# Windowed attention: the output projection in front of the exact scores in the TensorE order

## The chip, the core and the metric

The kernel runs on one core of one Trainium2 chip. The metric is the device time of one execution in microseconds (us); less is better. The engines are named as the profile names them: PE (TensorE, matmul; PEld is its weight load), DVE (VectorE), ACT (ScalarE), POOL (GpSimd) and SP (SyncE, which issues the transfers).

## What is computed

The input x is (2, 96, 256, 256). Two layers are run. The first holds the stage of this case, an attention over overlapping 16x16 windows, and then an MLP with a 5x5 depthwise convolution; the second is a clustering block. Before the attention, x is group-normalised and each pixel is layer-normalised over its 96 channels. The attention, cut to its core:

```python
q = (y @ wq).reshape(b * n, 256, 4, 16).transpose(0, 2, 1, 3)
k = (y @ wk).reshape(b * n, 256, 4, 16).transpose(0, 2, 1, 3)
v = (y @ wv).reshape(b * n, 256, 4, 24).transpose(0, 2, 1, 3)
scores = jnp.einsum('bhnd,bhmd->bhnm', q, k) / jnp.sqrt(jnp.float32(16))
attn = jax.nn.softmax(scores, axis=-1)
out = jnp.einsum('bhnm,bhmd->bhnd', attn, v)
tok = out @ wproj + tok          # added back at the window's place, overlaps shared
```

There are 19 x 19 windows for each of the two images, with a step of 14 pixels.

## The kernel before

The program is a sequence of stages, each a block in which every engine has its own list of instructions, ordered among each other by semaphores alone. `attention` is one of them. It walks 38 bands (19 rows of windows for each of 2 images), each of 19 windows, so 722 windows (`NW`), with 256 tokens (`TOK`) and 4 heads a window.

The windows go through a software pipeline that is written out by hand. In iteration n of the loop that each engine has, TensorE issues, in this order:

- `scores_for_max(n, 0)`: bf16 scores of heads 0 and 1 of window n, for their row maxima alone (L677, PSUM banks 0 and 1);
- in some iterations a chunk of the query and key projection for the next band, `queries_and_keys` (L662);
- `scores(n - 1)`: the exact fp32 scores of the window before, all four heads (L689, banks 2 to 5), 8 matmuls that the trace counts as 16 passes;
- `projection(n - 5)`: the output projection of the window five back (L712);
- `scores_for_max(n, 1)`: heads 2 and 3 (L677, banks 0 and 1 again);
- `attended(n - 2)`: exponentials times values (L700);
- `values(n - 1)` (L707);
- `maxima(n)`: turns the maxima into rows (L719).

`chunk_at(n)` says where a chunk stands: in windows 5 to 12 of every band but the last, 8 x 37 = 296 iterations.

PSUM bank 7 (`lin_ps`) takes the results of three of these groups in turn: the chunk, the projection and the values. `lin_free(v, i, m)` stands in front of each and waits until ScalarE has copied the earlier results away: v copies of values (`v_out`), i of chunks (`qk_out`), m of projections (`pr_out`). For `projection(n - 5)` in iteration n these are the copy of values(n - 2), the chunks so far, and the projection before it. For `values(n - 1)` they are the values before it, the chunks, and the copy of projection(n - 5) of the same iteration. `projection` also waits for `ot_done`, the turned output of DVE.

ScalarE's order in iteration n is: the copy of the chunk if there is one (L613), the exponential of heads 0 and 1 of window n-1 (L626), the copy of projection(n - 5) (L632), the exponential of heads 2 and 3 (L626), and the copy of values(n - 1) (L619). Each exponential waits for all of `scores(n - 1)`.

VectorE's order is: `maxima(n, 0)` (L753, a reduction over banks 0 and 1), `turn(n - 3)` (L760), `maxima(n, 1)` (L753), `denominators` (L764), `turn_back(n - 4)` (L770), and `queries_less_maxima(n)` (L777), which makes `qaug`, the input of `scores(n)`. The second `scores_for_max` waits for the first reduction; `maxima` on TensorE waits for the second.

GpSimd scales the output by the denominators (L559), adds the projected window to the band's rows (L572, which waits for `pr_out`) and turns the next band's input. SP moves rows and spreads the heads of each chunk.

Of the kernel before, what the change touches and what calls it, by code (L numbers as in the profile page):

```python
# [370 lines left out]
def attention(nc, x, yln, x2, xs, vdr, tdr, t, batches=B, bands=NWIN):  # L371
# [3 lines left out]
    NW = NB * NWIN  # L375
    YP = 8
    CK = W * PS // YP
    with ExitStack() as ctx:
# [44 lines left out]
        def where(m):  # L423
            return m // NWIN, m % NWIN
# [4 lines left out]
        def tokens(w, first=0, count=TOK):  # L429
            return slice(PS * at(w) + first, PS * at(w) + first + count)  # L430
# [25 lines left out]
        def chunk_at(n):  # L456

            nb, w = where(n)
            return (nb + 1, w - 5) if n < NW and nb + 1 < NB and 5 <= w < 5 + YP else None
# [189 lines left out]
        @block.tensor  # L649
        def _(pe):  # L650
            def lin_free(v, i, m):

                if v > 0:
                    pe.wait_ge(v_out, v)
                if i > 0:
                    pe.wait_ge(qk_out, i)
                if m > 0:
                    pe.wait_ge(pr_out, m)

            def queries_and_keys(n, c):  # L660
                pe.wait_ge(y_turned, YP * n + c + 1)
                pe.matmul(lin_ps, t["wqk"][:], y[:, n % 2, CK * c:CK * c + CK], start=True, stop=True).then_inc(qk_done, 1)  # L662

            def scores_for_max(m, p):
                n, w = where(m)
                if p == 0:
                    if m:
                        pe.wait_ge(max_done, 2 * m)
                    if w == 0:
                        for i in range(2):  # L670
                            pe.wait_ge(spread[i], 16 * TRANSFERS * (YP // 4) * (n + 1))
                else:
                    pe.wait_ge(max_done, 2 * m + 1)
                for j in range(2):
                    for g in range(2):
                        rows = slice(32 * (2 * p + g), 32 * (2 * p + g) + 32)
                        i = pe.matmul(psum[:, g, TOK * j:TOK * j + TOK], q_upper[rows, n % 2, tokens(w, 128 * j, 128)],  # L677
                                      k_upper[rows, n % 2, tokens(w)], start=True, stop=True)
                i.then_inc(s1_done, 1)

            def scores(m):
                n, w = where(m)
                pe.wait_ge(qaug_done, m + 1)
                if m:
                    pe.wait_ge(exp_done, 2 * m)
                for j in range(2):
                    for h in range(HEADS):
                        rows = slice(32 * h, 32 * h + 32)
                        i = pe.matmul(psum[:, 2 + h, TOK * j:TOK * j + TOK], k[rows, n % 2, tokens(w, 128 * j, 128)],  # L689
                                      qaug[rows, m % 2, :], start=True, stop=True)  # L690
                i.then_inc(s2_done, 1)

            def attended(m):
                pe.wait_ge(exp_done, 2 * m + 2)
                pe.wait_ge(v_out, m + 1)
                if m:
                    pe.wait_ge(turned_done, m)
                for z in range(2):
                    for h in range(HEADS):
                        i = pe.matmul(pv_ps[32 * h:32 * h + VC, 0:TOK], vaug[:, m % 2, z, h, :], E[:, m % 2, h, z * TOK:(z + 1) * TOK],  # L700
                                      start=(z == 0), stop=(z == 1))
                i.then_inc(pv_done, 1)

            def values(m):
                n, w = where(m)
                for j in range(2):
                    i = pe.matmul(lin_ps[:, j * C:(j + 1) * C], y[0:C, n % 2, tokens(w, 128 * j, 128)], t["wv"][:], start=True, stop=True)  # L707
                i.then_inc(v_done, 1)

            def projection(m):  # L710
                pe.wait_ge(ot_done, m + 1)
                pe.matmul(lin_ps[0:C, 0:TOK], t["wproj_heads"][:], ot[:, m % 2, :], start=True, stop=True).then_inc(proj_done, 1)  # L712

            def maxima(m):
                pe.wait_ge(max_done, 2 * m + 2)
                if m:
                    pe.wait_ge(qaug_done, m)
                for j in range(2):
                    i = pe.matmul(t_ps[:, 128 * j:128 * j + 128], mz[:, m % 2, j, :], t["neg_eye"][:], start=True, stop=True)  # L719
                i.then_inc(t_done, 1)  # L720

            pe.wait_ge(filled, 6)
            for c in range(YP):
                lin_free(0, c, 0)
                queries_and_keys(0, c)
            chunks = YP
            for n in range(NW + 5):
                if n < NW:
                    scores_for_max(n, 0)
                if chunk_at(n):  # L730
                    lin_free(n - 1, 0, n - 5)
                    queries_and_keys(*chunk_at(n))
                    chunks += 1
                if 0 <= n - 1 < NW:
                    scores(n - 1)
                if n >= 5:
                    lin_free(min(n - 1, NW), chunks, n - 5)
                    projection(n - 5)
                if n < NW:
                    scores_for_max(n, 1)  # L740
                if 0 <= n - 2 < NW:
                    attended(n - 2)
                if 0 <= n - 1 < NW:
                    lin_free(n - 1, chunks, n - 4)
                    values(n - 1)
                if n < NW:
                    maxima(n)
# [1288 lines left out]
```

## Time and profile before

| | |
|---|---|
| time, median of 3 runs | 7228.42 us (7219.73 to 7231.93) |
| span of the profiled execution | 7234.2 us |
| PE busy in the span | 6229.6 us (86%) |
| DVE busy | 4977.8 us (69%) |
| ACT busy | 3555.8 us (49%) |
| POOL busy | 2561.1 us (35%) |
| mean granted clock of TensorE | 0.941 |

The profiled execution lies 5.8 us, or 0.08%, above the median of the timed runs. The attention takes 3.4 ms of the span, from 684 to 4090 us; before it stand the normalisations and behind it the MLP, the convolution and the clustering. In a timeline row the first number is the start, in us from the start of the span, the second the length; equal instructions that stand together are merged into one row with their count, and a bracket tells how long the engine idled before and what ended that. PE's ends are modelled, so distances between starts are safer than ends.

### The profile page before, as it was taken

What the parts mean: (1) busy time and instruction counts of PE and PEld (TensorE: products, weight loads), DVE (VectorE), ACT (ScalarE), POOL (GpSimd) and SP (SyncE); (2) the same over time, 40 slices, a digit from 0 to 9 for tenths busy, and PEclk for the clock granted to TensorE, in tenths of its full rate; (3) what the DMA queues carried; (4) which work ended last, traced back from release to release, by engine and by line L of the source; (5) the groups of instructions that cost most, each with busy time, mean ns of one, the idle gap of its engine ahead of it and who ended that gap; (6) DMA issues with size and microseconds to landing.
All of it is one profiled execution on the core that took longest, in us unless ns stands there. A gap on an engine that the chain in (4) does not pass through costs nothing. (4 is left out here: it accounts for less than half of the span.)

```text
span 7234.2 us, 138671 instructions
## 1 busy us (share of the span) xinstructions
PE 6229.6 (86%) x52604; PEld 3161.5 (44%) x52604; DVE 4977.8 (69%) x7538; ACT 3555.8 (49%) x5600; POOL 2561.1 (35%) x3401
## 2 busy tenths in 40 slices
PE   0885999999999999999999689979999566588885
PEld 0332555555554544555555333335555011076662
DVE  6785777777777777777777555548888445556664
ACT  0553666666666666666666356654444111143340
POOL 0443555555555555555555466630000000000000
PEclk9997999999999999999999899999999788789985
DMA  7785454554554444444544378879897999736666
GB/s 304 194 244 152 90 115 113 113 113 112 113 113 92 110 111 112 113 112 114 116 112 103 86 235 237 238 247 355 342 346 279 284 306 311 226 95 191 185 190 180
DMA packets 461711, 1303.16 MB, mean 180 GB/s; under 512 B 158148, under 2 KB 163268, under 8 KB 416964
## 3 DMA queue, kind: packets, MB, share of 16 engines
q1 hardware_dynamic: 400564, 1141.10, 56.2%
q10 hardware_dynamic: 53328, 102.85, 4.8%
q0 software_dynamic: 7168, 50.34, 2.0%
q8 instruction: 432, 7.08, 0.4%
q14 instruction: 219, 1.79, 0.1%
HBM read 731.14 MB, written 508.40 MB: 171 GB/s over the span
## 5 line engine op out<-in xcount | busy, mean ns | idle before, releaser
L753 DVE TENSOR_REDUCE at_mz<-at_ps 128x4 bf16<-128x1024 f32 x1444 | 1774.5, 1229 | 792.1 <-PE at_ps L677 791.5
L626 ACT ACTIVATE at_E<-at_ps 128x1024 f32<-128x1024 f32 x1444 | 1500.7, 1040 | 801.7 <-PE at_ps L689 801.7
L689 PE MATMUL at_ps<-at_qaug,at_k 32*128 32x256 f32 x11552 | 835.2, 403 | 79.2 <-DVE at_qaug L777 78.0
L700 PE MATMUL at_ps<-at_E,at_vaug 128*32 128x256 f32 x11552 | 776.9, 386 | 1.9 <-issue 1.9
L1216 PE MATMUL cv_ps<-cv_yin,cv_band 128*128 128x384 f32 x2304 | 746.0, 486 | 27.5 <-DMA cv_yin<-y_mlp 27.5
L1236 DVE TENSOR_TENSOR cv_yin<-cv_gl,cv_yin 64x384 f32<-64x384 f32 x1152 | 637.5, 553 | 151.3 <-ACT cv_gl L1227 143.5
L689 PEld LDWEIGHTS at_ps<-at_qaug,at_k 32*128 32x128 f32 x11552 | 525.4, 185 | 443.9 <-issue 226.0
L555 POOL TENSOR_TENSOR at_share<-at_rden,t_share 128x8 f32<-128x8 f32 x722 | 146.9, 204 | 1444.7 <-DVE at_rden L764 1444.6
L677 PE MATMUL at_ps<-at_k,at_q 32*128 32x256 bf16 x5776 | 580.7, 277 | 9.5 <-DMA at_k<-at_packed 7.4
L1216 PEld LDWEIGHTS cv_ps<-cv_yin,cv_band 128*128 128x128 f32 x2304 | 436.4, 189 | 337.4 <-DMA cv_yin<-y_mlp 28.4
L1227 ACT ACTIVATE cv_gl<-cv_ps,cv_bias 128x384 f32<-128x384 f32 x576 | 334.4, 581 | 438.4 <-PE cv_ps L1216 438.4
L1498 POOL MEMSET cs_eps<- 96x1 f32 x1 | 0.1, 95 | 1500.9 <-POOLq L1246 1500.9
L707 PEld LDWEIGHTS at_ps<-t_wv,at_y 96*128 96x128 f32 x2888 | 378.0, 190 | 301.2 <-issue 301.2
L707 PE MATMUL at_ps<-t_wv,at_y 96*128 96x96 f32 x2888 | 496.7, 295 | 2.5 <-issue 2.4
L572 POOL TENSOR_TENSOR at_acc<-at_prs,at_acc 96x256 f32<-96x256 f32 x722 | 495.1, 686 | 3.1 <-ACT at_prs L632 3.1
L712 PE MATMUL at_ps<-at_ot,t_wproj_heads 128*96 128x256 f32 x1444 | 487.4, 419 | 2.2 <-ACT at_prs L632 1.8
L559 POOL TENSOR_TENSOR at_on<-at_turned,at_share 128x256 f32<-128x256 f32 x722 | 444.1, 615 | 104.4 <-DVE at_ot L770 1.3
L1754 PE MATMUL cl_ps<-c_rhs,cl_xu 97*128 97x208 f32 x2048 | 445.4, 375 | 40.1 <-DMA cl_xu<-x 33.6
L1364 DVE SCALAR_TENSOR_TENSOR f_xa<-f_ps,f_b,f_xa 128x256 f32<-128x256 f32 x384 | 227.0, 667 | 345.7 <-PE f_ps L1347 344.9
L1754 PEld LDWEIGHTS cl_ps<-c_rhs,cl_xu 97*128 97x128 f32 x2048 | 395.1, 210 | 109.8 <-issue 67.3
L1344 PE MATMUL f_ps<-f_sa,f_wa 128*32 128x512 f32 (+1 forms) x1728 | 236.3, 619 | 239.9 <-DMA f_sbb<-s_mlp 238.3
L632 ACT ACTIVATE at_prs<-at_ps 96x256 f32<-96x256 f32 x722 | 426.9, 591 | 3.9 <-PE at_ps L712 3.6
(210 smaller groups left out, 9384.4 us busy)
## 6 DMA issues: line engine op xcount, KB each, us to landing
cv_yin<-y_mlp SPq DMA_DIRECT2D x48, 2340.0 KB, 14.7
s_mlp<-cv_yin SPq DMA_DIRECT2D x48, 2340.0 KB, 8.3
at_rows_in<-y_attention SPq DMA_DIRECT2D x38, 1536.0 KB, 14.4
gn_xin<-in_x SPq DMA_DIRECT2D x16, 3072.0 KB, 23.2
ln_xin<-in_x SPq DMA_DIRECT2D x192, 256.0 KB, 7.6
y_attention<-ln_xin SPq DMA_DIRECT2D x192, 256.0 KB, 3.8
cl_xu<-x SPq DMA_DIRECT2D x128, 384.0 KB, 3.8
cl_xv<-x SPq DMA_DIRECT2D x64, 768.0 KB, 6.4
```

The lines of the kernel that those rows point to most:

```text
L559: pool.tensor_tensor(on[:, s, :].rearrange("p (a d) -> p a d", d=VC), turned[:, s, :].rearrange("p (a d) -> p a d", d=VC), share[:, s, :]. ...
L572: pool.tensor_tensor(a, prs[:, m % 2, :].rearrange("p (r c) -> p r c", c=PS), a, ALU.add).then_inc(added, 1)
L626: act.activation(E[:, m % 2, 2 * p:2 * p + 2, :], psum[:, 2 + 2 * p:4 + 2 * p, :], ACT.Exp).then_inc(exp_done, 1)
L677: i = pe.matmul(psum[:, g, TOK * j:TOK * j + TOK], q_upper[rows, n % 2, tokens(w, 128 * j, 128)], k_upper[rows, n % 2, tokens(w)], start=T ...
L689: i = pe.matmul(psum[:, 2 + h, TOK * j:TOK * j + TOK], k[rows, n % 2, tokens(w, 128 * j, 128)], qaug[rows, m % 2, :], start=True, stop=True)
L700: i = pe.matmul(pv_ps[32 * h:32 * h + VC, 0:TOK], vaug[:, m % 2, z, h, :], E[:, m % 2, h, z * TOK:(z + 1) * TOK], start=(z == 0), stop=(z ...
L707: i = pe.matmul(lin_ps[:, j * C:(j + 1) * C], y[0:C, n % 2, tokens(w, 128 * j, 128)], t["wv"][:], start=True, stop=True)
L712: pe.matmul(lin_ps[0:C, 0:TOK], t["wproj_heads"][:], ot[:, m % 2, :], start=True, stop=True).then_inc(proj_done, 1)
L753: dve.tensor_reduce(mz[:, m % 2].rearrange("p j (h c) -> p h j c", c=32)[:, 2 * p:2 * p + 2, :, DQ], psum[:, 0:2, :].rearrange("p h (j n) ...
L1216: m = pe.matmul(psum[:, n % NB, 0:3 * RUN], band[:, s, c, a, :], yin[:, s, c, 3 * u:3 * u + 3, GAP * a:GAP * a + RUN], start=(a == 0), sto ...
L1236: i = dve.tensor_tensor(yc, gl[half_rows(f), n % NG, :].rearrange("p (t n) -> p t n", n=RUN), yc, ALU.add)
L1754: m = pe.matmul(psum[:, 2 * half + g // 2, 256 * (g % 2):256 * (g % 2) + NFC], xu[:, n % XS, 128 * tile:128 * tile + 128], t["rhs"][:, f * ...
```

## The change

In iterations that have no chunk, and from n = 5 on, the wait `lin_free` and `projection(n - 5)` are issued in front of `scores(n - 1)` and no longer behind it. In iterations with a chunk the order stays: chunk, scores, projection. No instruction is added or removed, and the order of ScalarE, VectorE, GpSimd and SP is untouched.

```diff
@@ -731,9 +731,13 @@
                     lin_free(n - 1, 0, n - 5)
                     queries_and_keys(*chunk_at(n))
                     chunks += 1
+                first = n >= 5 and not chunk_at(n)
+                if first:
+                    lin_free(min(n - 1, NW), chunks, n - 5)
+                    projection(n - 5)
                 if 0 <= n - 1 < NW:
                     scores(n - 1)
-                if n >= 5:
+                if n >= 5 and not first:
                     lin_free(min(n - 1, NW), chunks, n - 5)
                     projection(n - 5)
                 if n < NW:
```

## Rows read from the trace of the kernel before

**Rows 1.** Busy time and granted clock of two stretches (window, its length, engines, clock, DMA).

```profile
core 0: us, PE busy (x) PEld busy (x) DVE busy (x) ACT busy (x) POOL busy (x), PEclk, DMA share, GB/s
1500.00:2000.00 500.00, 489.07 (x5194) 251.57 (x5194) 378.84 (x638) 314.41 (x473) 289.41 (x456) 1.00 0.48 109
4300.00:4400.00 100.00, 82.89 (x508) 33.29 (x512) 46.44 (x29) 54.01 (x73) 52.74 (x28) 0.91 0.86 256
```

**Rows 2.** Timeline, one iteration without a chunk: start us, length us, engine, line, operation, wait.

```profile
2004.00 1.15 PE L689 MATMUL at_ps<-at_qaug,at_k 32*128 32x256 f32 x16 [0.18 <-DVE at_qaug L777]
...
2005.07 0.67 PE L712 MATMUL at_ps<-at_ot,t_wproj_heads 128*96 128x256 f32 x2
...
2005.21 1.02 ACT L626 ACTIVATE at_E<-at_ps 128x1024 f32<-128x1024 f32 x1 [1.48 <-PE at_ps L689]
...
2005.68 0.40 PE L677 MATMUL at_ps<-at_k,at_q 32*128 32x256 bf16 x4
...
2006.12 1.23 DVE L753 TENSOR_REDUCE at_mz<-at_ps 128x4 bf16<-128x1024 f32 x1 [0.68 <-PE at_ps L677]
...
2006.13 0.59 ACT L632 ACTIVATE at_prs<-at_ps 96x256 f32<-96x256 f32 x1
...
2006.51 1.06 ACT L626 ACTIVATE at_E<-at_ps 128x1024 f32<-128x1024 f32 x1
...
2007.01 0.69 PE L707 MATMUL at_ps<-t_wv,at_y 96*128 96x96 f32 x4
...
2007.53 0.28 PE L719 MATMUL at_ps<-t_neg_eye,at_mz 128*128 128x128 bf16 x2
...
2007.73 0.33 ACT L619 ACTIVATE at_vaug<-at_ps 128x192 f32<-128x192 f32 x1 [0.16 <-PE at_ps L707]
...
2007.74 0.40 PE L677 MATMUL at_ps<-at_k,at_q 32*128 32x256 bf16 x4
...
2007.84 0.42 DVE L777 TENSOR_TENSOR at_qaug<-at_ps,at_q 128x256 f32<-128x256 f32 x1
...
2008.32 1.15 PE L689 MATMUL at_ps<-at_qaug,at_k 32*128 32x256 f32 x16 [0.18 <-DVE at_qaug L777]
```

**Rows 3.** Waits of TensorE over the run: waited for, us in total, times, longest.

```profile
PE at_ps L689 <- DVE at_qaug L777: 78.0, 420, 0.5
```

**Rows 4.** Timeline, the beginning of an iteration with a chunk.

```profile
1957.70 0.33 ACT L619 ACTIVATE at_vaug<-at_ps 128x192 f32<-128x192 f32 x1
...
1957.70 0.40 PE L677 MATMUL at_ps<-at_k,at_q 32*128 32x256 bf16 x4
...
1958.08 1.12 PE L662 MATMUL at_ps<-at_y,t_wqk 97*128 97x512 f32 x2
...
1959.13 1.15 PE L689 MATMUL at_ps<-at_qaug,at_k 32*128 32x256 f32 x16
```

**Rows 5.** Timeline, the last iteration that has scores and the one behind it.

```profile
4080.35 1.15 PE L689 MATMUL at_ps<-at_qaug,at_k 32*128 32x256 f32 x16 [0.52 <-DVE at_qaug L777]
...
4081.56 1.02 ACT L626 ACTIVATE at_E<-at_ps 128x1024 f32<-128x1024 f32 x1 [1.48 <-PE at_ps L689]
...
4082.03 1.07 PE L700 MATMUL at_ps<-at_E,at_vaug 128*32 128x256 f32 x16
...
4082.48 0.59 ACT L632 ACTIVATE at_prs<-at_ps 96x256 f32<-96x256 f32 x1
...
4083.18 0.52 PEld L707 LDWEIGHTS at_ps<-t_wv,at_y 96*128 96x128 f32 x4 [0.57 <-issue]
...
4083.91 0.33 ACT L619 ACTIVATE at_vaug<-at_ps 128x192 f32<-128x192 f32 x1
...
4084.29 0.67 PE L712 MATMUL at_ps<-at_ot,t_wproj_heads 128*96 128x256 f32 x2 [0.42 <-ACT at_vaug L619]
...
4084.89 1.07 PE L700 MATMUL at_ps<-at_E,at_vaug 128*32 128x256 f32 x16
```

**Rows 6.** Timeline, an early iteration that has no projection.

```profile
699.79 2.09 PE L689 MATMUL at_ps<-at_qaug,at_k 32*128 32x256 f32 x16
...
701.67 0.64 PE L677 MATMUL at_ps<-at_k,at_q 32*128 32x256 bf16 x4
```

## The prediction

> **What bounds the kernel now.** I read the page first for the stages, then the busy time of a stretch inside the attention, then the timeline of single iterations, and last the waits. In the attention PE is busy for 489 of 500 us and its clock is granted in full [rows 1], while the other engines have a fifth or more of idle time. That looks like a stage bound by PE, but the timeline of one iteration without a chunk shows a ring over PE and DVE. Take the start of the exact scores (L689) as S. The projection starts at S+1.07, the second bf16 scores at S+1.68, their reduction on DVE (L753) at S+2.12; its end at S+3.35 is just ahead of the turning matmuls L719 at S+3.53, these lead to L777 on DVE at S+3.84, and that releases the next exact scores at S+4.32 [rows 2]. So an iteration takes 4.33 us (two decimals round), and PE idles 0.18 us at the exact scores, 420 times in all [rows 3]. The chain of waits for the whole span ends in the last stage and says nothing here.
>
> ScalarE isn't on that ring, and what matters is how near it runs to it. The first exponential starts at S+1.21, L632 at S+2.13 and ends at S+2.72. The values (L707), which may not start before that end, start at S+3.01: 0.29 us of slack. The copy of the values (L619) starts at S+3.73 and ends at S+4.06. The projection, which may not start before that end, comes at S'+1.07 = S+5.40: more than a microsecond of slack [rows 2].
>
> **The change part by part.** It touches each iteration without a chunk whose number is 5 or more and that has scores. Scores stand in iterations 1 to 722, chunks in 296 of these, the first of them in 5 to 12, so 722 - 4 - 296 = 422 iterations are touched. This fits the 420 waits for L777 [rows 3]. The four iterations at the very end have no scores, and nothing moves there.
>
> What is taken away: the projection leaves the stretch between the exact scores and the second bf16 scores. In the iteration with no projection the second bf16 scores follow the exact ones after 1.88 us, where the group of exact scores is 2.09 us long, at half the clock [rows 6]; the same share of 1.15 us is 1.03 us. So they come 1.03 to 1.08 us behind S, where they came at 1.68. The reductions, the turning matmuls and L777 move up with them by 0.6 us, and the wait for L777 goes.
>
> What takes its place is two waits on ScalarE, each for PSUM bank 7, because ScalarE's work stays tied to the exact scores, which now stand behind the projection.
>
> First, the values wait for L632. PE would reach them 1.33 us behind the second bf16 scores [rows 2], at S+2.36 to S+2.41. But L632 still ends at S+2.72. The wait is visible once in the trace of before: in the last iteration with scores, where the second bf16 scores are missing, L632 starts 2.13 us behind S and ends at S+2.72, and the weight load of the values comes at S+2.83, although the group before it (L700) started at S+1.68 and ends, as modelled, at S+2.75, and a group starts some 0.08 us ahead of such an end (as L712 behind L689) [rows 5, 2]; without a wait it would have been S+2.67. I take 2.83 with its 0.11 us from the end to the release. The lower bound of that edge is 0.05 us, the distance from the end of L619 to the chunk that waits for it [rows 4]. Behind this wait stand the turning matmuls and the next bf16 scores on PE, and L777 waits for those.
>
> Second, the projection waits for L619. That copy starts 0.73 us behind the values [rows 5], at S+3.56 (by its own queue, L632 + 0.38 and an exponential of 1.06 us with their usual overlap of 0.1, it could start at S+3.5 [rows 2], so the values decide). It ends at S+3.89, and the projection starts 0.05 us later, at S+3.94: this too stands in the tail [rows 5]. The PE route to the same point is as long: values at S+2.83, next bf16 scores 0.73 later, and 0.38 us until a group of another shape can start behind them [rows 2, 4], together S+3.94. Behind the waiting projection stand the exact scores, and behind those both exponentials on ACT and, over the second bf16 scores, the reduction on DVE.
>
> The projection costs 0.60 us from its start to the start of what follows, whether L677 or L700 follows [rows 2, 5]. So the next exact scores start at S+4.54. They need L777: turning matmuls 0.52 behind the values, L777 0.31 later, end at S+4.08. That is 0.46 us early, so the old ring really is off the path. The other inputs are there too. The reduction of window n's second half ends at about S+2.75, the turning matmuls come no earlier than S+3.24. The two bf16 groups share banks 0 and 1: the first reduction of the next window starts behind L777, at about S+4.1, and ends at S+5.3; the second bf16 scores come at S'+1.03 = S+5.57.
>
> The sum, by the kind of iteration. From one without a chunk to the next: 4.54 for 4.33, +0.21, 385 times. From one with a chunk to one without: the values come as before at S+3.01, L619 ends at S+4.07, the projection starts at S+4.12, the exact scores at S+4.72, +0.39, 37 times. From one without to one with a chunk: the chunk now starts at S+3.94 and not at S+4.12, and the exact scores come 1.05 us behind it [rows 4] in both cases, -0.18, 36 times. Chunk to chunk: no change. 385 x 0.21 + 37 x 0.39 - 36 x 0.18 = 80.9 + 14.4 - 6.5 = 88.8 us. Nothing else moves: no transfer is issued anew or passed, SP's and POOL's lists are the same. POOL's addition L572 waits for L632, which ends at S+2.72, but in POOL's queue it stands behind L559, and that needs denominators which DVE makes behind the second reduction, so no earlier than S+2.75. The other stages cost nothing, since each begins after the attention has ended.
>
> On the profiled execution this gives 7234.2 + 88.8 = 7323.0 us; its span is 5.8 us above the median of the runs, so the median becomes 7228.4 + 88.8 = 7317 us.
>
> The clock: with the change PE idles some 0.4 us in front of the values in each 4.54 us, where the stretch now has it nearly without a gap and at full clock. A stretch behind the attention with PE busy for 83 of 100 us has a mean granted clock of 0.91 [rows 1], so part of it ran at 1.2 in place of 2.4 GHz. But the tail, with 0.42 us idle in front of its projection, keeps the durations of full clock (0.67 and 1.07 us) [rows 5]. I take no loss. The Trainium skill (TensorE: Matmul & The Clock Gate, A second HAM failure mode: psum-queue depth-cycling) reports a kernel whose short pauses between groups of matmuls made the clock swing between its two levels; by that rule part of the iterations would run slowly, which is the third rival.
>
> **The rivals.** Faster: the projection fills the pause at the exact scores, and nothing new binds. This would be so if the values could start as soon as PE is there. An iteration is then 1.03 to 1.08 + 1.33 + 0.73 + 0.38 + 0.60 = 4.07 to 4.12 us, 0.21 to 0.26 us less than now, 422 times: 7118 to 7140 us. For it speaks that L632 has 0.29 us of slack now. Against it: the slack turns at once into a wait when the second bf16 scores move up by more than 0.29 us, and they move by 0.6. It decides only if L632's end comes 0.3 us sooner than in every row.
>
> No change: the projection is cheaper in its new place. If the exact scores could follow it by 0.38 us, the gap behind a group of bf16 scores, and not by 0.60, the ring would be 4.32 us and the time 7228. Against it, the 0.60 stands in front of two different groups.
>
> Slower still, by the clock: in half-clock iterations the exact scores take 2.09 in place of 1.15 us [rows 2, 6], and the values and the projection on the new ring stretch likewise, 2.4 us of PE work by a factor 1.8, about +2 us an iteration. With one in ten of the 422 in that state it is 42 x 2 = 84 us more: 7400 us.
>
> That the change doesn't do what it says can be excluded: the condition is a constant of each iteration, and the two waits in front of the projection name copies that are issued ahead of it.
>
> **How the numbers follow.** Two waits in a ring: 0.87, predicted 7317. Faster: 0.05. No change: 0.04. Clock: 0.04. The range of the likeliest case: with the shorter edge of 0.05 us behind L632 the ring is 0.06 us shorter, 25 us in all, 7292; an edge or a group 0.1 us longer than in the rows gives 42 us more, 7359. I take 7290 to 7360, which leaves out the other cases. A measurement here tells 0.2%, some 14 us, from no change. Faster by over that 0.05, within it 0.04, slower 0.91.
>
> **What the profile after would show.** The exact scores at a distance of 4.54 us in iterations without a chunk and 5.17 between two with one; no wait of L689 for L777; PE idle before the values, released by L632, and before the projection, released by L619; the second bf16 scores at S+1.03 to 1.08; the granted clock of the attention still at 1.00. A distance near 4.1 would show the first rival, one at 4.33 the second, and a clock under 0.98 there the third. The prediction falls if the values don't wait for L632.

## The result and the profile after

The changed kernel takes 7316.41 us (median of 4 runs, 7297.62 to 7319.35) where the kernel before takes 7226.08 us in the same comparison (7219.73 to 7231.93). The ratio is 1.0113, with a 95% interval of 1.0097 to 1.0130: slower by 1.1%, clear of the noise. The medians lie 90 us apart; the ratio, which is estimated from all runs of both kernels, stands for 82 us. The forecast was 7317 us.

The page of the changed kernel: span, busy times, and two groups (busy us and mean ns | idle time before them and what ended it).

```profile
span 7315.0 us, 138671 instructions
...
PE 6184.9 (85%) x52604; PEld 3191.1 (44%) x52604; DVE 4978.3 (68%) x7538; ACT 3546.2 (48%) x5600; POOL 2561.9 (35%) x3401
...
L626 ACT ACTIVATE at_E<-at_ps 128x1024 f32<-128x1024 f32 x1444 | 1498.9, 1038 | 968.5 <-PE at_ps L689 968.5
...
L689 PE MATMUL at_ps<-at_qaug,at_k 32*128 32x256 f32 x11552 | 834.7, 402 | 1.9 <-issue 1.8
```

TensorE is busy for 45 us less than before while the span is 80.8 us longer. One pass of the exact scores takes 402 ns as before (403), so it isn't the instructions that have become dearer; the engine idles more. The exact scores (L689) hardly wait any more (1.9 us in all); before, they waited 78 us for L777 [rows 3]. In their place the values (L707) wait 204.7 us for L632, and the exponentials (L626) wait 968.5 us for the exact scores, where that was 801.7 us. The waits by pair (us in total, times, longest) show both new ones, each about as often as there are touched iterations (422):

```profile
PE at_ps L707 <- ACT at_prs L632: 204.7, 419, 0.7
...
PEld at_ps L712 <- ACT at_vaug L619: 111.7, 422, 0.6
```

The timeline of one such iteration (L757 and L781 are L753 and L777 of before, four lines further down):

```profile
2039.33 1.15 PE L689 MATMUL at_ps<-at_qaug,at_k 32*128 32x256 f32 x16
...
2040.31 0.39 PE L677 MATMUL at_ps<-at_k,at_q 32*128 32x256 bf16 x4
...
2040.54 1.02 ACT L626 ACTIVATE at_E<-at_ps 128x1024 f32<-128x1024 f32 x1 [1.87 <-PE at_ps L689]
...
2041.46 0.58 ACT L632 ACTIVATE at_prs<-at_ps 96x256 f32<-96x256 f32 x1
...
2042.16 0.52 PEld L707 LDWEIGHTS at_ps<-t_wv,at_y 96*128 96x128 f32 x4 [0.94 <-issue]
...
2042.88 0.33 ACT L619 ACTIVATE at_vaug<-at_ps 128x192 f32<-128x192 f32 x1
...
2042.89 0.40 PE L677 MATMUL at_ps<-at_k,at_q 32*128 32x256 bf16 x4
...
2043.00 0.42 DVE L781 TENSOR_TENSOR at_qaug<-at_ps,at_q 128x256 f32<-128x256 f32 x1 [0.61 <-PE at_ps L719]
...
2043.27 0.67 PE L712 MATMUL at_ps<-at_ot,t_wproj_heads 128*96 128x256 f32 x2
...
2043.87 1.15 PE L689 MATMUL at_ps<-at_qaug,at_k 32*128 32x256 f32 x16
```

With S = 2039.33: second bf16 scores S+0.98, exponential S+1.21, L632 S+2.13, weight load of the values S+2.83, their copy S+3.55, projection S+3.94, next exact scores S+4.54. L781 ends at S+4.09, 0.45 us before its result is needed: the ring of before is off the path [rows 2].

ScalarE's first exponentials give the distances at the edges of a chunk stretch, since they follow the exact scores by 1.21 us in 712 of the 722 windows:

```profile
1117.94 1.02 ACT L626 ACTIVATE at_E<-at_ps 128x1024 f32<-128x1024 f32 x1 [0.51 <-PE at_ps L689]
...
1122.66 1.02 ACT L626 ACTIVATE at_E<-at_ps 128x1024 f32<-128x1024 f32 x1 [1.87 <-PE at_ps L689]
...
1168.07 1.02 ACT L626 ACTIVATE at_E<-at_ps 128x1024 f32<-128x1024 f32 x1 [1.87 <-PE at_ps L689]
...
1173.06 1.02 ACT L626 ACTIVATE at_E<-at_ps 128x1024 f32<-128x1024 f32 x1 [0.51 <-PE at_ps L689]
```

From an iteration with a chunk to one without it is 4.72 us, between two without 4.54, from one without to one with 4.99. Over the whole attention, its first three steps left out, the medians are 4.54 (385 steps), 4.72 (37), 4.99 (37) and 5.17 (259 between chunks); before they were 4.33, 4.33, 5.17 and 5.17.

The busy time of the stretch of [rows 1] that lies in the attention:

```profile
core 0: us, PE busy (x) PEld busy (x) DVE busy (x) ACT busy (x) POOL busy (x), PEclk, DMA share, GB/s
1500.00:2000.00 500.00, 469.19 (x5092) 250.91 (x5091) 372.28 (x626) 303.86 (x458) 275.06 (x441) 1.00 0.47 108
```

The clock stayed at 1.00 with 20 us less of PE work in 500 us.

### The profile page after: what moved, and what is told of

It reads as the page before. It is cut to its first block and busy times, and to the rows that moved or that the text cites. A ratio compares the mean times of both kernels' runs of the same rounds, so it can differ in the third digit from the quotient of the medians.

```text
span 7315.0 us, 138671 instructions
## 1 busy us (share of the span) xinstructions
PE 6184.9 (85%) x52604; PEld 3191.1 (44%) x52604; DVE 4978.3 (68%) x7538; ACT 3546.2 (48%) x5600; POOL 2561.9 (35%) x3401
## 5 line engine op out<-in xcount | busy, mean ns | idle before, releaser
L757 DVE TENSOR_REDUCE at_mz<-at_ps 128x4 bf16<-128x1024 f32 x1444 | 1774.2, 1229 | 657.4 <-PE at_ps L677 656.8
L626 ACT ACTIVATE at_E<-at_ps 128x1024 f32<-128x1024 f32 x1444 | 1498.9, 1038 | 968.5 <-PE at_ps L689 968.5
L689 PE MATMUL at_ps<-at_qaug,at_k 32*128 32x256 f32 x11552 | 834.7, 402 | 1.9 <-issue 1.8
L689 PEld LDWEIGHTS at_ps<-at_qaug,at_k 32*128 32x128 f32 x11552 | 525.4, 185 | 397.2 <-issue 378.8
L707 PE MATMUL at_ps<-t_wv,at_y 96*128 96x96 f32 x2888 | 485.0, 291 | 204.7 <-ACT at_prs L632 204.7
L707 PEld LDWEIGHTS at_ps<-t_wv,at_y 96*128 96x128 f32 x2888 | 378.2, 191 | 522.5 <-issue 522.4
L781 DVE TENSOR_TENSOR at_qaug<-at_ps,at_q 128x256 f32<-128x256 f32 x722 | 306.3, 424 | 287.3 <-PE at_ps L719 264.8
```

The lines of the kernel that those rows point to most:

```text
L626: act.activation(E[:, m % 2, 2 * p:2 * p + 2, :], psum[:, 2 + 2 * p:4 + 2 * p, :], ACT.Exp).then_inc(exp_done, 1)
L757: dve.tensor_reduce(mz[:, m % 2].rearrange("p j (h c) -> p h j c", c=32)[:, 2 * p:2 * p + 2, :, DQ], psum[:, 0:2, :].rearrange("p h (j n) ...
```

## The experiments

The comparisons below stand beside runs of the kernel before on the same chip, whose medians were 7236 to 7241 us; so the ratios, not the microseconds, are set against each other. A difference that is given beside a ratio is worked out from it. Distances are medians over the attention.

**The copy of the projection first.** TensorE's order is that of the changed kernel; only ScalarE's order differs.

```diff
             for n in range(NW + 5):
                 if chunk_at(n):
                     queries_and_keys(*chunk_at(n))
+                first = n >= 5 and not chunk_at(n)
+                if first:
+                    projected(n - 5)
                 if 0 <= n - 1 < NW:
                     exponential(n - 1, 0)
-                if n >= 5:
+                if n >= 5 and not first:
                     projected(n - 5)
```

> The changed kernel, with ScalarE's copy of the projection (L632) in front of the first exponential in the same iterations in which the projection stands in front of the exact scores. Theory (the loss is the wait of the values for L632, which stood behind an exponential that needs the exact scores): the copy now falls into ScalarE's idle time before the exponentials. With S the start of the exact scores: exponentials at S+1.21 and S+2.13, second bf16 scores S+0.98, values S+2.31 without a wait, their copy at S+3.09 to S+3.42, projection S+3.47, next exact scores S+4.07. From one iteration without a chunk to the next 4.07 us (4.54 in the changed kernel, 4.33 before), from one with a chunk to one without 4.72, the other way 4.52 (before 5.17). Sum against before: 385 x -0.26 + 37 x 0.39 - 36 x 0.65 = -109 us, some 7117 us. Rival (TensorE's own order costs more, for instance the exact scores behind a group of another shape): the order of TensorE is that of the changed kernel, so the distance stays at 4.5 us and the time near 7316 us.

Measured: 7123.5 us, ratio 0.9854 (0.9830 to 0.9877), some 105 us less than before. The distance between iterations without a chunk is 4.03 us; at the edges 4.72 and 4.48. The timeline, with the exact scores now L692, the values L710 and the projection L715:

```profile
2047.93 1.15 PE L692 MATMUL at_ps<-at_qaug,at_k 32*128 32x256 f32 x16
...
2048.04 0.60 ACT L632 ACTIVATE at_prs<-at_ps 96x256 f32<-96x256 f32 x1 [0.76 <-PE at_ps L715]
...
2049.15 1.94 ACT L626 ACTIVATE at_E<-at_ps 128x1024 f32<-128x1024 f32 x2 [0.50 <-PE at_ps L692]
...
2050.24 0.69 PE L710 MATMUL at_ps<-t_wv,at_y 96*128 96x96 f32 x4
...
2050.97 0.34 ACT L619 ACTIVATE at_vaug<-at_ps 128x192 f32<-128x192 f32 x1
...
2051.36 0.67 PE L715 MATMUL at_ps<-at_ot,t_wproj_heads 128*96 128x256 f32 x2
...
2051.96 1.15 PE L692 MATMUL at_ps<-at_qaug,at_k 32*128 32x256 f32 x16
```

L632 starts at S+0.11, in ScalarE's idle time, and ends long before the values. These start at S+2.31 with no wait. I had expected 4.07, with the copy L619 behind the exponential at S+3.09; it starts at S+3.04, 0.73 us behind the values, as in the rows of before [rows 5]. The rival, by which TensorE's own order costs the time, is refuted: that order is unchanged and the loss has become a gain. This version is faster than both kernels.

**The copy of the projection last.** The opposite move.

```diff
                 if 0 <= n - 1 < NW:
                     exponential(n - 1, 0)
-                if n >= 5:
+                if n >= 5 and not first:
                     projected(n - 5)
                 if 0 <= n - 1 < NW:
                     exponential(n - 1, 1)
+                if first:
+                    projected(n - 5)
+                if 0 <= n - 1 < NW:
                     values(n - 1)
```

> The changed kernel, with ScalarE's copy L632 behind the second exponential in the iterations without a chunk, the opposite move of the run that put it first. Theory (the values wait for L632): the copy starts at S+3.08 and ends at S+3.67, the values come at S+3.78, their copy ends at S+4.84, the projection starts at S+4.89 and the next exact scores at S+5.49: 1.16 us more than before the change in 385 steps, 0.77 more in 36, 0.39 in 37, together +489 us, some 7715 us. Rival (TensorE's own order costs): L632 has no part in it, the time stays near 7316 us.

Measured: 7829.8 us, ratio 1.0814 (1.0792 to 1.0835), some 589 us more. The undisturbed distance is 5.46 us for the 5.49 that were expected, so the mechanism and its size hold. The total is 100 us above the 489 that were expected, and the starts and lengths of the exact scores (here L693) show where that comes from:

```profile
2025.53 1.15 PE L693 MATMUL at_ps<-at_qaug,at_k 32*128 32x256 f32 x16
...
2030.99 1.81 PE L693 MATMUL at_ps<-at_qaug,at_k 32*128 32x256 f32 x16
...
2037.09 1.15 PE L693 MATMUL at_ps<-at_qaug,at_k 32*128 32x256 f32 x16
```

One step of 5.46 us, then one of 6.10 us that begins with exact scores of 1.81 us in place of 1.15. The column behind POOL's in the following row, a stretch of 500 us, is the granted clock: 0.95, where the kernel before has 0.99 in the same stretch.

```profile
2500.00:3000.00 500.00, 436.01 (x4430) 229.16 (x4428) 323.39 (x545) 270.62 (x402) 229.86 (x369) 0.95 0.42 93
```

TensorE idles 1.4 us in front of the values in each touched iteration here, and its clock stands at the lower level for part of the time: 188 of 718 distances are longer than the undisturbed one of their kind by over 0.08 us, 143 us in all, and each of the 188 overlaps with a stretch at the lower level. In the kernel before such long distances take 17 us. This is the clock rival of the prediction. It came, but only at a pause three times that of the changed kernel.

**The wait alone.** `lin_free` in front of the exact scores, the projection behind them.

```diff
                 if first:
                     lin_free(min(n - 1, NW), chunks, n - 5)
-                    projection(n - 5)
                 if 0 <= n - 1 < NW:
                     scores(n - 1)
-                if n >= 5 and not first:
+                if first:
+                    projection(n - 5)
+                elif n >= 5:
```

> The wait for the copies (lin_free) alone stands in front of the exact scores, the projection stays behind them as before the change. Theory: the copy of the values ends at S+4.06, the exact scores come at S+4.32 for L777 anyway, so the wait costs nothing: distance 4.33 us, time as before the change (7226 us, within 10). Rival (it is the wait in front of the exact scores that costs, whatever stands behind it): slower, up to the 7316 us of the change.

Measured: 7338.0 us, ratio 1.0145 (1.0120 to 1.0171). My theory missed here. The timeline:

```profile
2041.04 0.33 ACT L619 ACTIVATE at_vaug<-at_ps 128x192 f32<-128x192 f32 x1 [0.17 <-PE at_ps L707]
...
2041.15 0.42 DVE L782 TENSOR_TENSOR at_qaug<-at_ps,at_q 128x256 f32<-128x256 f32 x1
...
2041.80 0.77 PEld L689 LDWEIGHTS at_ps<-at_qaug,at_k 32*128 32x128 f32 x16 [0.65 <-ACT at_vaug L619]
...
2041.84 1.15 PE L689 MATMUL at_ps<-at_qaug,at_k 32*128 32x256 f32 x16 [0.39 <-DVE at_qaug L782]
...
2046.36 1.15 PE L689 MATMUL at_ps<-at_qaug,at_k 32*128 32x256 f32 x16 [0.39 <-DVE at_qaug L782]
```

L619 ends at 2041.37, L782 (L777 of before) at 2041.57, and the weight load of the exact scores comes at 2041.80: 0.23 us behind the later of the two, where it was 0.06 before [rows 2]. The distance is 4.53 us, which is 0.20 x 422 = 84 of the 105 us that the ratio stands for; in the profile the attention grew by 90 us and the stages behind it by 15, for which the edit has no part. So three waits in a row cost 0.20 us though each is fulfilled before L782 ends. It looked as if this could be the cause of the change's own loss, since it also moves these waits. Four runs took it apart.

**One wait, and two, in front of the exact scores.** In each the projection with its `lin_free` stays behind the scores, as before the change; the lines below stand under `if first:`, with `first` as in the change (cut here).

```diff
 # one wait, on ScalarE's copy of the values
+                    pe.wait_ge(v_out, min(n - 1, NW))
 # one wait, long fulfilled
+                    pe.wait_ge(qk_out, chunks)
 # two waits, long fulfilled
+                    pe.wait_ge(qk_out, chunks)
+                    pe.wait_ge(pr_out, max(n - 5, 1))
```

> Of the three waits of lin_free only that for the copy of the values (v_out) stands in front of the exact scores, the full lin_free and the projection stand behind them as before the change. With all three in front, the exact scores came every 4.53 us instead of 4.33, 0.23 us behind the end of L777 where it is 0.06 before. Theory N (it is the number of waits in a row on TensorE behind the one that blocks: five there, three here): distance 4.33 us, time as before, 7226 to 7236 us. Theory B (it is the blocking wait on ScalarE in front, whatever the number): distance 4.53, some 90 us slower.

> The two other waits of lin_free (qk_out and pr_out, both long fulfilled) stand in front of the exact scores, that for v_out doesn't; the rest as before the change. Theory N (number of waits in a row: four here): as they are fulfilled they pass while the bf16 scores are still being issued; at most 0.1 us of the 0.2 shows, distance 4.33 to 4.43. Theory B (the blocking wait in front costs): 4.33 us, time as before.

> One fulfilled wait (qk_out) in front of the exact scores where the earlier run had two (qk_out and pr_out: 4.53 us), the projection behind the scores, the rest as before the change. Theory F with a fixed price for each: half of the 0.20 us, distance 4.43 us, some 42 us more than before. Rival (a threshold, as by a short queue of waits that two of lin_free and two of the scores overfill and three don't): 4.33 to 4.38 us, at most 20 us more.

Measured: ratios 1.0060 (1.0038 to 1.0081), 1.0133 (1.0116 to 1.0150) and 1.0055 (1.0037 to 1.0074); distances 4.37, 4.53 and 4.37 us. The exact scores with the one wait for v_out, two in a row:

```profile
2041.58 1.15 PE L689 MATMUL at_ps<-at_qaug,at_k 32*128 32x256 f32 x16 [0.23 <-issue]
...
2045.95 1.15 PE L689 MATMUL at_ps<-at_qaug,at_k 32*128 32x256 f32 x16 [0.23 <-issue]
```

And with the two fulfilled waits, behind L781 (L777 of before):

```profile
1210.20 0.43 DVE L781 TENSOR_TENSOR at_qaug<-at_ps,at_q 128x256 f32<-128x256 f32 x1
...
1210.86 0.77 PEld L689 LDWEIGHTS at_ps<-at_qaug,at_k 32*128 32x128 f32 x16 [0.65 <-issue]
```

L781 ends at 1210.63 and the weight load comes at 1210.86, the same 0.23 us as with three waits. Theory B, that the wait for ScalarE costs, is refuted: without it the price is the same. Theory N missed as well, with 4.33 us for one wait and at most 4.43 for the two. A fixed price for each wait is refuted too: one costs 0.05 us, two cost 0.20. The distance of 4.37 us for the one fulfilled wait lies within the 4.33 to 4.38 of the rival there, that the price sets in behind a threshold; its total doesn't (40 us more, not 20 at most). In either run with one wait the distance is worth 0.05 x 422 = 20 us, which is only half of what the ratio stands for. The profiles have the rest mainly in single long steps, which take 52 and 39 us there and 17 us in the kernel before; the last section comes to these.

**The same waits behind.** All five waits in front of the exact scores, those of `lin_free` last.

```diff
                 pe.wait_ge(qaug_done, m + 1)
                 if m:
                     pe.wait_ge(exp_done, 2 * m)
+                if also:
+                    lin_free(*also)
```

(Cut: `also` holds the three counts in the touched iterations and is None in the others; the projection behind these scores has no `lin_free` of its own.)

> All five waits in front of the exact scores, but the three of lin_free behind the two of the scores (qaug_done and exp_done), so that the wait for L777 is first and blocks alone; the projection behind the scores. Theory N (each wait in a row behind the blocking one costs TensorE time): four of them stand behind the one that blocks, as with all three in front, so distance 4.53 or more. Theory B (only a blocking wait on ScalarE in front costs): v_out is fulfilled by then, distance 4.33.

Measured: ratio 1.0042 (1.0029 to 1.0054), distance 4.33 us.

```profile
2042.27 0.43 DVE L782 TENSOR_TENSOR at_qaug<-at_ps,at_q 128x256 f32<-128x256 f32 x1
...
2042.75 0.74 PEld L691 LDWEIGHTS at_ps<-at_qaug,at_k 32*128 32x128 f32 x16 [0.47 <-DVE at_qaug L782]
...
2042.75 1.15 PE L691 MATMUL at_ps<-at_qaug,at_k 32*128 32x256 f32 x16 [0.19 <-DVE at_qaug L782]
...
2047.08 1.15 PE L691 MATMUL at_ps<-at_qaug,at_k 32*128 32x256 f32 x16 [0.18 <-DVE at_qaug L782]
```

The weight load follows L782 (L777 of before) by 0.05 us, as before the change. So five waits in a row cost nothing when the one that decides stands first. Theory N as stated expected 4.53 and falls as well. What the runs agree on: a fulfilled wait costs TensorE time when it stands in front of the wait that decides, and none behind it. The distances are those of before, and yet the runs are 0.4% slower; the last section comes to that.

**The values with one wait.** This carries the finding over to the changed kernel, where two fulfilled waits stand in front of the values' wait for L632.

```diff
                 if 0 <= n - 1 < NW:
-                    lin_free(n - 1, chunks, n - 4)
+                    if first:
+                        lin_free(0, 0, n - 4)
+                    else:
+                        lin_free(n - 1, chunks, n - 4)
                     values(n - 1)
```

> The changed kernel; in its iterations without a chunk the values wait for pr_out alone (the copy L632); v_out and qk_out, which the projection ahead of them has already waited for, are left out. In the changed kernel the weight load of the values comes 0.11 us behind the end of L632, with two fulfilled waits in front of the one that blocks. Theory F (fulfilled waits in front of the one that decides cost up to 0.1 us each, those behind it nothing, as the runs with waits in front of the exact scores showed): the edge falls to 0.05 or 0.06 us, the ring from 4.54 to 4.48 or 4.49, as far as the second exponential lets the copy of the values start (S+3.50): 20 to 25 us less, 7295 us by the before of 7226. Rival (the edge is ScalarE's own, between the end in the profile and the signal): 4.54 us, 7316 us.

Measured: 7297.7 us, ratio 1.0079 (1.0059 to 1.0099), distance 4.48 us.

```profile
2042.77 0.59 ACT L632 ACTIVATE at_prs<-at_ps 96x256 f32<-96x256 f32 x1
...
2043.41 0.52 PEld L707 LDWEIGHTS at_ps<-t_wv,at_y 96*128 96x128 f32 x4 [0.88 <-ACT at_prs L632]
```

L632 ends at 2043.36 and the weight load comes 0.05 us later, where it was 0.11; 4.48 or 4.49 us were expected. The waits are worth 0.06 of the 0.21 us in the changed kernel; 0.15 us remain with them gone, so they aren't the main cause.

**The copy of the values cut short.** ScalarE copies 24 of the 192 elements; the rest of the values is left out.

```diff
-                act.activation(vaug[:, m % 2, :, :, 0:DV].rearrange("p z h d -> p (z h) d"),
-                               lin_ps[:, 0:2 * C].rearrange("p (a d) -> p a d", d=DV), ACT.Copy).then_inc(v_out, 1)
+                act.activation(vaug[:, m % 2, 0, 0, 0:DV], lin_ps[:, 0:DV], ACT.Copy).then_inc(v_out, 1)
```

> The changed kernel, with the copy of the values (L619) cut to 24 of 192 elements a partition; the rest of the values is left out of the computation. Theory: two routes from the values to the projection are equally long, one over L619 and one over TensorE's own groups (0.73 us to the next bf16 scores and 0.38 us behind them). With L619 some 0.13 us shorter the second still holds: distance 4.53 to 4.54 us, time within 10 us of 7316. Rival (the wait for L619 alone sets the ring): 0.13 us less in each of 422 iterations, some 55 us less, 7260 us.

Measured: 7288.5 us, ratio 1.0073 (1.0048 to 1.0097), distance 4.50 us. In its timeline the bf16 scores are L676, the projection L711, the exact scores L688:

```profile
2047.52 1.15 PE L688 MATMUL at_ps<-at_qaug,at_k 32*128 32x256 f32 x16
...
2051.07 0.19 ACT L619 ACTIVATE at_vaug<-at_ps 128x24 f32<-128x24 f32 x1
...
2051.08 0.40 PE L676 MATMUL at_ps<-at_k,at_q 32*128 32x256 bf16 x4
...
2051.41 0.67 PE L711 MATMUL at_ps<-at_ot,t_wproj_heads 128*96 128x256 f32 x2
...
2052.01 1.15 PE L688 MATMUL at_ps<-at_qaug,at_k 32*128 32x256 f32 x16
```

The copy ends at 2051.26, and the projection starts 0.15 us later, 0.33 us behind the start of the bf16 scores. I had expected 4.53 to 4.54 us and a time within 10 us of the changed kernel's, and the rival some 55 us less: the truth lies between. The two routes are both there, but 0.05 us apart: TensorE's own is shorter, and the wait for L619 decides by that much in the changed kernel. It does so in the chunk iterations too (5.13 for 5.17 us). 0.04 us in 422 + 296 = 718 steps is 29 us, and the ratio is lower than that of the change by 0.4%, which is 29 us too, though both ratios are uncertain by 0.2%.

**The copy of the projection cut short.** 16 of 256 elements; the rest of the projection's output is left out.

```diff
-                act.activation(prs[:, m % 2, :].rearrange("p (r c) -> p c r", c=PS), lin_ps[0:C, 0:TOK].rearrange("p (c r) -> p c r", r=PS),
-                               ACT.Copy).then_inc(pr_out, 1)
+                act.activation(prs[:, m % 2, 0:PS], lin_ps[0:C, 0:PS], ACT.Copy).then_inc(pr_out, 1)
```

(Cut: GpSimd clears `prs` once, in front of the loop, and the engines wait for that once.)

> The changed kernel, with the copy of the projection (L632) cut to 16 of 256 elements a partition; the rest of the projection's output is left out. Theory: L632 shrinks from 0.59 to some 0.2 us, the values come at S+2.44 and not S+2.83, their copy behind the second exponential ends at about S+3.56, next exact scores S+4.15 to S+4.21. Against before 385 x -0.15 + 37 x 0.39 - 36 x 0.5 = -62 us, some 7165 us. Rival (TensorE's own order): no effect, near 7316 us.

Measured: 7156.2 us, ratio 0.9894 (0.9870 to 0.9918), distance 4.13 us (4.15 to 4.21 expected, and 62 us less than before, where the ratio stands for 77). Here L633 is the short copy:

```profile
1124.13 1.15 PE L689 MATMUL at_ps<-at_qaug,at_k 32*128 32x256 f32 x16
...
1126.26 0.17 ACT L633 ACTIVATE at_prs<-at_ps 96x16 f32<-96x16 f32 x1
...
1126.55 0.52 PEld L707 LDWEIGHTS at_ps<-t_wv,at_y 96*128 96x128 f32 x4 [0.53 <-issue]
...
1128.26 1.15 PE L689 MATMUL at_ps<-at_qaug,at_k 32*128 32x256 f32 x16
```

The copy is 0.17 us long, the values come at S+2.42 (2.44 expected), 0.41 us earlier than in the changed kernel, and the distance shrinks by the same 0.41 us. Length for length, L632 is on the ring.

**Copy first, and few waits.** The first experiment with the waits left out that others imply: the projection keeps v_out and its input, the values keep pr_out.

```diff
                 if first:
-                    lin_free(min(n - 1, NW), chunks, n - 5)
+                    if n <= NW:
+                        lin_free(n - 1, 0, 0)
+                    else:
+                        lin_free(min(n - 1, NW), chunks, n - 5)
                     projection(n - 5)
...
-                    lin_free(n - 1, chunks, n - 4)
+                    if first:
+                        lin_free(0, 0, n - 4)
+                    else:
+                        lin_free(n - 1, chunks, n - 4)
                     values(n - 1)
```

> The run with ScalarE's copy first (4.03 us, ratio to before 0.985), with the waits that others imply left out in the iterations without a chunk: the projection waits for v_out and its input, the values for pr_out. Neither has a fulfilled wait in front of one that blocks: v_out is the first of the projection's, and the values don't wait in that kernel. So theory F expects no change: distance 4.03 us, ratio 0.985. Rival (each wait costs TensorE time wherever it stands): three waits less, up to 0.1 us each, distance 3.9 us or less and some 50 us less.

Measured: 7128.5 us, ratio 0.9848 (0.9824 to 0.9871), distance 4.03 us: no change, as theory F has it: in that kernel no fulfilled wait stands in front of one that blocks.

## Why the prediction was right

**Two waits in a ring.** This was the step that carried the sum, and it held. The values wait for L632 419 times and the projection for L619 422 times, and 422 iterations had been counted. The order of starts in the changed kernel agrees with the one worked out from the tail of the trace before [rows 5] to 0.01 us at every start but that of the second bf16 scores. The cause is shown, not only argued, by three runs that leave TensorE's order alone: L632 moved forward turns +1.1% into -1.5%, moved back makes it +8.1% (in part by the clock), and cut by 0.42 us it takes 0.41 us from each step between two iterations without a chunk.

**The sizes.** 4.54, 4.72 and 4.99 us were forecast and 4.54, 4.72 and 4.99 measured. By first and last exact scores the attention grew from 3391.5 to 3476.8 us, by 85.3. The medians of the steps account for 90.3 us, where the sum had 88.8; steps beyond their median by over 0.08 us take 17.2 us before and 12.2 us after, which gives 5.0 us back. The span grew by 80.8 us: the stages behind the attention were shorter by some 7 us in this execution and those ahead longer by some 2, for which the change has no part. The sizes of the steps are thus worked out; that the median of the runs meets the forecast within 1 us is luck, as the four runs of the changed kernel alone lie 22 us apart and the ratio stands for 82 us, not 90.

**The second bf16 scores.** Expected at S+1.03 to S+1.08, found at S+0.98. The share taken from a group at half clock [rows 6] was a poor scale for full clock. It costs nothing, as the values wait for ScalarE anyway.

**The two routes of equal length.** This step was wrong by 0.05 us. I took 0.38 us from the start of the bf16 scores to the group behind them from the chunk of [rows 4], as TensorE's own distance. The run with the short copy shows 0.33 us; in those rows the chunk was itself held by L619. The sum doesn't feel it, because the longer of the two routes was the one with the row.

**The edge behind L632.** Between 0.05 and 0.11 us I took the higher, and it was right. The reason is now known: 0.06 us of it are two fulfilled waits that stand in front of the one that blocks. The lower bound is what the edge becomes without them: the ring is then 4.48 us, and the ratio of 1.0079 is 57 us over the kernel before, near the 64 us of that bound.

**The rivals.** The faster one needed L632's end 0.3 us sooner; the run that moves the copy forward supplies this and gives 7124 us, within the 7118 to 7140 of that rival, at a distance of 4.03 us where it had 4.07 to 4.12. That the total fits is in part luck: the steps between two iterations without a chunk gained more than the rival had, 0.30 us each, and single long steps took 16 us of it back. Its price was about right, and its condition was not met. No change: the projection does cost 0.60 us in its new place. The clock: 1.00 in the changed kernel. By the Trainium skill (TensorE: Matmul & The Clock Gate, A second HAM failure mode: psum-queue depth-cycling) short pauses between groups of matmuls made the clock of one kernel swing. The run with the copy last agrees, with a pause of 1.4 us in an iteration of 5.46 (granted clock 0.95); the changed kernel, with some 0.5 us in 4.54, doesn't.

## What to carry to other kernels

When a group of matmuls is moved, ask of every other engine whose work is tied to it whether the group behind the moved one still finds its buffer free: here 0.29 us of slack on ScalarE stood behind a gain of 0.6 us on TensorE. Move the copy together with the matmul that it empties; the pair was worth 1.5%, the matmul alone cost 1.1%. A place in the trace where the pipeline runs empty can show, once, the wait that a new order will have every time.

## What the runs showed of the hardware

Waits on TensorE that are already fulfilled are not free. In front of the exact scores, one ahead of the wait that decides cost 0.05 us in each iteration, two cost 0.20 us and three (the last of them fulfilled 0.20 us early) also 0.20; behind the wait that decides, three cost nothing. In front of the values' wait two cost 0.06 us, where TensorE had arrived some 0.5 us before the release, and none where nothing was waited for. Why the second costs three times as much as the first is open. It was not tried whether matmuls between the waits would hide them.

A second observation concerns single long steps, and no run was made on it. Apart from the run with the copy last, each profile has 3 to 38 steps of the attention that are longer than the median of their kind, by up to 5.6 us. They make 17.2 us in the kernel before and 12.2 us in the changed one, 49 us with the waits behind, 1.9 us with the values' one wait, and 34 us with the copy first. The profile puts TensorE's pauses there down to issue. One of the longest in the kernel before has its pause inside the exact scores:

```profile
2635.34 0.70 PE L689 MATMUL at_ps<-at_qaug,at_k 32*128 32x256 f32 x5 [0.18 <-DVE at_qaug L777]
2637.12 1.44 PE L689 MATMUL at_ps<-at_qaug,at_k 32*128 32x256 f32 x11 [1.07 <-issue]
...
2643.90 2.09 PE L689 MATMUL at_ps<-at_qaug,at_k 32*128 32x256 f32 x16
```

The profile's DMA queue q8, whose kind its page gives as instruction, has packets of 16 KB, and one comes every 11.5 us of the attention. The one in question runs from 2633.48 to 2635.59, and TensorE goes on 1.53 us behind its end. In the 12 profiles 169 of the long steps have a pause over 0.3 us, and 162 of these pauses end 1.25 to 1.85 us behind the end of such a packet, where chance alone would give one in twenty. So TensorE most likely waits there for its next instructions. That is read from the traces; no run changed it. Behind the longest pauses the clock falls to its lower level, as in the last exact scores above (2.09 us for 1.15): 12 of the 17.2 us before lie in steps that overlap with such a stretch. Nearly all long steps, 271 of 286, begin in the last four windows of a band or the first two of the next, and why just there is open.

The amount differs between these profiles, of which there is one for each kernel, by up to 0.7% of the time. So a ratio within half a per cent of 1, as that of the run with the waits behind, can be of this kind though every steady distance is unchanged.
